# Gate by logits, and split one-pass products in the first expert of a mixture layer

**Trace summary.** The page is one execution under the profiler, slowest core; times in us unless marked ns, Lnnn a source line. Parts: engine busy times, 40 slices in busy tenths (PEclk is TensorE's granted clock), DMA queues, the critical chain, the costliest instruction groups (busy, mean ns, idle before and its releaser), DMA issues.

```text
span 246.9 us, 4999 instructions
## 1 busy us (share of the span) xinstructions
PE 236.1 (96%) x1914; PEld 202.1 (82%) x1914; DVE 140.3 (57%) x356; ACT 112.0 (45%) x255; POOL 60.3 (24%) x91
## 2 busy tenths in 40 slices
PE   7999999999999999999899599999999999999993
PEld 6899767787787787678765598899998999999992
DVE  3688666545444454552338985322447766776672
ACT  1468621442332323241050100845952887878860
POOL 2559453334443333333130001511300000000000
PEclk9999999999999999999999979999999999999998
DMA  5976000000000000039351405071026588888501
GB/s 153 329 263 208 3 4 0 3 0 3 0 3 0 4 0 3 0 83 317 124 173 11 162 0 170 5 294 43 4 100 241 167 261 262 288 261 304 164 3 46
DMA packets 20863, 27.51 MB, mean 111 GB/s; under 512 B 5464, under 2 KB 16480, under 8 KB 20832
## 3 DMA queue, kind: packets, MB, share of 16 engines
q1 hardware_dynamic: 20624, 27.02, 33.3%
q10 hardware_dynamic: 208, 0.09, 0.1%
HBM read 26.84 MB, written 0.26 MB: 110 GB/s over the span
## 4 chain that ended last, share of the span: by engine, by line
PE 82%; DVE 10%; DMA 3%; ACT 1%; issue 1%; POOL 1%; SPq 1%; DVEq 0%; ACTq 0%
PE bank L724 12%; PE bank L1083 10%; PE bank L715 10%; PE bank L1157 9%; PE bank L774 6%; PE bank L753 5%; PE bank L739 5%; PE bank L1024 3%; PE bank L1051 3%; PE bank L684 3%; DVE kv L1767 3%; PE bank L1058 3%; PE bank L1031 3%; PE bank L988 2%; DMA keys<-in_ctx 2%; PE bank L1013 2%
## 5 line engine op out<-in xcount | busy, mean ns | idle before, releaser
L573 POOL TENSOR_SCALAR p_sb<-p_sb,rrec 128x320 f32<-128x320 f32 x32 | 34.4, 1087 | 52.9 <-DVE rrec L1598 52.9
L1287 ACT ACTIVATE p_sb<-s_sb,nmax_s 128x320 f32<-128x320 f32 x32 | 17.7, 555 | 39.9 <-DVE nmax_s L1584 39.9
L1083 PE MATMUL bank<-xg,eW 128*128 128x128 f32 x224 | 26.2, 275 | 0.0
L1083 PEld LDWEIGHTS bank<-xg,eW 128*128 128x128 f32 x224 | 25.6, 192 | 0.3 <-issue 0.3
L1609 DVE COPY v_ctx<-bank 128x512 f32<-128x512 f32 x16 | 11.1, 692 | 22.8 <-PE bank L724 22.8
L1584 DVE CUSTOM_DVE_ANT_0 s_sb<-bank,neg_mask 128x320 f32<-128x320 f32 x32 | 14.4, 488 | 10.5 <-PE bank L739 10.3
L1443 ACT ACTIVATE hT<-bank,vec_cols 128x128 f32<-128x128 f32 x56 | 18.4, 365 | 3.6 <-PE bank L1083 1.6
L715 PE MATMUL bank<-xT_high,Wk_high 128*128 128x256 f32 x80 | 17.7, 302 | 0.5 <-ACT kT L1274 0.5
L1886 DVE TENSOR_TENSOR eW_low<-eW,eW_high 128x2048 fp32r<-128x2048 f32 x7 | 16.0, 2292 | 3.6 <-ACT eW_high L1449 3.6
L1591 DVE COPY pT<-bank 128x384 f32<-128x384 f32 x32 | 16.3, 551 | 3.1 <-PE bank L753 3.1
L1914 DVE TENSOR_TENSOR h_low<-hT,h_high 128x512 fp32r<-128x512 f32 x14 | 9.7, 692 | 11.8 <-ACT h_high L1461 11.8
(11 more groups left out here) (229 smaller groups left out, 492.9 us busy)
## 6 DMA issues: line engine op xcount, KB each, us to landing
eW<-in_L_ffn_W SPq DMA_DIRECT2D x16, 1024.0 KB, 5.2
aW<-in_L_attn_W SPq DMA_DIRECT2D x2, 1024.0 KB, 7.1
Wq<-in_L_xattn_Wq SPq DMA_DIRECT2D x2, 512.0 KB, 6.7
Wk<-in_L_xattn_Wkv SPq DMA_DIRECT2D x2, 512.0 KB, 7.9
keys<-in_ctx SPq DMA_DIRECT2D x4, 256.0 KB, 4.4
Wv<-in_L_xattn_Wkv SPq DMA_DIRECT2D x1, 1024.0 KB, 7.9
Wout<-in_L_xattn_Wout SPq DMA_DIRECT2D x1, 1024.0 KB, 8.7
aWV<-in_L_attn_W_V SPq DMA_DIRECT2D x2, 512.0 KB, 4.8
```

Of the source, the lines that this page charges most:

```text
L573: pool.tensor_scalar(here, here, rrec[:, j:j + 1], None, ALU.mult).then_inc(p_scaled, 1)
L1083: last = pe.matmul(bank[f % 4][:, 0:tokens], eW1[k][:, d, f * P:(f + 1) * P], tokens_in[:, d, :], start=(d == 0), stop=(d == DT - 1))
L1287: act.activation(p_sb[:, b % 2, j, data_cols(b)], s_sb[:, j, :], ACT.Exp, bias=nmax_s[:, j:j + 1], scale=-1.0, accum_out=rsum[:, n:n + 1]) ...
```

**Timings so far.**

| what | value |
|---|---|
| time, median of 3 (lowest to highest) | 249.29 us (248.88 to 250.0) |
| time of the profiled execution | 248.73 us |
| span of its trace | 246.9 us |
| mean granted TensorE clock | 0.989 |
| TensorE products, busy | 236.1 us (96%) |
| VectorE, busy | 140.3 us (57%) |
| ScalarE, busy | 112.0 us (45%) |
| GpSimd, busy | 60.3 us (24%) |
| chain that ended last: PE, DVE, DMA | 82%, 10%, 3% |

**Computes.**

```python
gate = jax.nn.softmax(flat_x @ w_gate.T, axis=-1)
topk_scores, topk_idx = jax.lax.top_k(gate, 2)
cw = (jax.nn.one_hot(topk_idx, 8, dtype=flat_x.dtype) * topk_scores[..., None]).sum(axis=1)
h = jax.nn.gelu(jnp.einsum('td,edh->teh', flat_x, W1) + b1, approximate=False)
y = jnp.einsum('teh,ehd->ted', h, W2) + b2
out = jnp.einsum('ted,te->td', y, cw)
x = x + out            # flat_x is the layer norm of x
```

**Modification.** The two experts of a token are found from the logits (`max` and `max_index` on the PSUM bank) ahead of the exponential. The exponential moves behind the first expert's GELUs on ScalarE, and the weights `cw` are formed late as exp times reciprocal times `chosen`; their transposition (now into bank 2) and its copy `cwT` move behind the picks. The first expert's second layer becomes three one-pass products of high and low parts, as in the other experts. ScalarE rounds `eW2[0]` and `hT`, and VectorE subtracts for the low parts. For tile 1 the parts of `hT` use a free piece of `eW2_low`. The counts of the chosen move ahead of the second half of tile 1's hidden layer.

```diff
+        first_h = ((h_high[:], h_low[:]), (eW2_low[:, 1, :, 0:P], eW2_low[:, 1, :, P:2 * P]))
 # TensorE
             def first_out(tt):
-                for f in range(FT):
-                    pe.wait_ge(eh_act, tt * FT + f + 1)
-                    last = pe.matmul(bank[4 + tt][:, 0:D], hT[:, 0, f, tt * P:(tt + 1) * P], eW2[0][:, f, :],
-                                     start=(f == 0), stop=(f == FT - 1))
+                high, low = first_h[tt]
+                for n, (h, w) in enumerate(((high, eW2_high), (high, eW2_low), (low, eW2_high))):
+                    for f in range(FT):
+                        if f % HALF == 0:
+                            pe.wait_ge(first_w2_low if n == 1 else first_w2_high, f // HALF + 1)
+                            pe.wait_ge(first_h_low if n == 2 else first_h_high, 2 * tt + f // HALF + 1)
+                        last = pe.matmul(bank[4 + tt][:, 0:D], h[:, f, :], w[:, 0, f, :],
+                                         start=(n == 0 and f == 0), stop=(n == 2 and f == FT - 1))
                 return last
...
             first_hidden(1, range(FT // 2))
-            pe.wait_ge(ld_e2[0], 16)
             first_out(0)
-            first_hidden(1, range(FT // 2, FT))
-
-            pe.wait_ge(cw_ready, 1)
+
+            pe.wait_ge(chosen_ready, 1)
             pe.matmul(bank[6][:, 0:NE], until[:], chosen[:, 0, :], start=True, stop=True)
...
-            for tt in range(TT):
-                last = pe.transpose(bank[7][0:NE, tt * P:(tt + 1) * P], cw[:, tt, :], ident[:])
-            last.then_inc(cwt_done, 1)
+            first_hidden(1, range(FT // 2, FT))
             first_out(1).then_inc(ey_done, 1)
             pe.wait_ge(z_split, 1)
             pick_group(0, 0, bank[6])
+            pe.wait_ge(gate_exp, 1)
+            pick_group(0, 1, bank[7])
+            pe.wait_ge(eh_act, 2 * FT)
+            pe.wait_ge(cw_ready, 1)
+            for tt in range(TT):
+                last = pe.transpose(bank[2][0:NE, tt * P:(tt + 1) * P], cw[:, tt, :], ident[:])
+            last.then_inc(cwt_done, 1)
+            turn_pick((1, 2), bank[3])
             pe.wait_ge(cwt_evac, 1)
-            pick_group(0, 1, bank[7])
-            turn_pick((1, 2), bank[3])
             pe.wait_ge(moe_plan_ready, 1)
 # ScalarE
                 read_out_z(1, tt, zT, V_LN2W, V_LN2B)
+                if tt == 1:
+                    for half in range(2):
+                        at = slice(half * HALF, (half + 1) * HALF)
+                        act.wait_ge(ld_e2[0], 16)
+                        act.wait_ge(ao_done, TT)
+                        act.activation(eW2_high[:, 0, at, :], eW2[0][:, at, :], ACT.Copy).then_inc(first_w2_high, 1)
...
             first_gelu(0, range(FT - 2, FT))
+            def high_first(tt):
+                for half in range(2):
+                    at = slice(half * HALF, (half + 1) * HALF)
+                    act.wait_ge(eh_act, tt * FT + (half + 1) * HALF)
+                    act.activation(first_h[tt][0][:, at, :], hT[:, 0, at, tt * P:(tt + 1) * P], ACT.Copy).then_inc(first_h_high, 1)
+
+            high_first(0)
+            first_gelu(1, range(FT))
+            high_first(1)
             act.wait_ge(gate_nmax, 1)
             for tt in range(TT):
                 ins = act.activation(g_exp[:, tt, :], bank[7][:, tt * NE:(tt + 1) * NE], ACT.Exp, bias=g_nmax[:, tt:tt + 1],
                                      accum_out=g_sum[:, tt:tt + 1])
             ins.then_inc(gate_exp, 1)
-            first_gelu(1, range(FT))
 # VectorE
+                half = slice(tt * HALF, (tt + 1) * HALF)
+                if tt == 0:
+                    dve.wait_ge(first_w2_high, 1)
+                    dve.tensor_tensor(eW2_low[:, 0, half, :], eW2[0][:, half, :], eW2_high[:, 0, half, :], ALU.subtract).then_inc(first_w2_low, 1)
                 dve.wait_ge(m2_done, tt + 1)
                 link(dve.tensor_tensor(acc[:, tt, :], bank[(0, 7)[tt]][:, 0:D], resid[:, tt, :], ALU.add))
                 layer_norm(2, tt, z_sb, acc)
+                if tt == 0:
+                    half = slice(HALF, FT)
+                    dve.wait_ge(first_w2_high, 2)
+                    dve.tensor_tensor(eW2_low[:, 0, half, :], eW2[0][:, half, :], eW2_high[:, 0, half, :], ALU.subtract).then_inc(first_w2_low, 1)
+
+            def low_first(tt):
+                high, low = first_h[tt]
+                for half in range(2):
+                    at = slice(half * HALF, (half + 1) * HALF)
+                    dve.wait_ge(first_h_high, 2 * tt + half + 1)
+                    dve.tensor_tensor(low[:, at, :], hT[:, 0, at, tt * P:(tt + 1) * P], high[:, at, :], ALU.subtract).then_inc(first_h_low, 1)
...
             dve.tensor_scalar(g_nmax[:], g_max[:, :, 0], -1.0, None, ALU.mult).then_inc(gate_nmax, 1)
-            dve.wait_ge(gate_exp, 1)
-            link(dve.reciprocal(g_rec[:], g_sum[:]))
-            for tt in range(TT):
-                ins = dve.tensor_scalar(g_prob[:, tt, :], g_exp[:, tt, :], g_rec[:, tt:tt + 1], None, ALU.mult)
-            link(ins)
-            for tt in range(TT):
-                ins = dve.max(top_v[:, tt, :], g_prob[:, tt, :])
-            link(ins)
-            for tt in range(TT):
-                ins = dve.max_index(top_i[:, tt, :], top_v[:, tt, :], g_prob[:, tt, :])
+            for tt in range(TT):
+                ins = dve.max_index(top_i[:, tt, :], g_max[:, tt, :], bank[7][:, tt * NE:(tt + 1) * NE])
             link(ins)
             link(dve.tensor_copy(top_f[:], top_i[:]))
...
-            dve.tensor_tensor(chosen[:], chosen0[:], chosen1[:], ALU.add)
-            link(dve.tensor_tensor(cw[:], cw0[:], cw1[:], ALU.add))
-            dve.sem_inc(cw_ready, 1)
+            link(dve.tensor_tensor(chosen[:], chosen0[:], chosen1[:], ALU.add))
+            dve.sem_inc(chosen_ready, 1)
+            low_first(0)
...
             build_picks(0)
+            build_picks(1)
+            low_first(1)
+            dve.wait_ge(gate_exp, 1)
+            link(dve.reciprocal(g_rec[:], g_sum[:]))
+            for tt in range(TT):
+                ins = dve.scalar_tensor_tensor(out=cw[:, tt, :], in0=g_exp[:, tt, :], scalar=g_rec[:, tt:tt + 1],
+                                               in1=chosen[:, tt, :], op0=ALU.mult, op1=ALU.mult)
+            link(ins)
+            dve.sem_inc(cw_ready, 1)
             dve.wait_ge(cwt_done, 1)
-            dve.tensor_copy(cwT[:], bank[7][0:NE, 0:TOK]).then_inc(cwt_evac, 1)
-            build_picks(1)
+            dve.tensor_copy(cwT[:], bank[2][0:NE, 0:TOK]).then_inc(cwt_evac, 1)
             add_expert(0)
```

More of the change, by code:

```diff
@@ L317, in perceiver_block @@
         g_rec = sb("g_rec", [P, TT])
-        g_prob = sb("g_prob", [P, TT, NE])
-        top_v = sb("top_v", [P, TT, 8])
         top_i = sb("top_i", [P, TT, 8], U32)
         top_f = sb("top_f", [P, TT, 8])
-        cw0 = sb("cw0", [P, TT, NE])
-        cw1 = sb("cw1", [P, TT, NE])
         cw = sb("cw", [P, TT, NE])
@@ L399, in perceiver_block @@
         w2_high_ready, w2_low_ready = sem("w2_high_ready"), sem("w2_low_ready")
+        first_w2_high, first_w2_low = sem("first_w2_high"), sem("first_w2_low")
+        first_h_high, first_h_low, chosen_ready = sem("first_h_high"), sem("first_h_low"), sem("chosen_ready")
         h_high_ready, h_low_ready = sem("h_high_ready"), sem("h_low_ready")
@@ L1833, in _ @@
             for tt in range(TT):
-                dve.tensor_scalar(cw0[:, tt, :], iota_e[:], top_f[:, tt, 0:1], top_v[:, tt, 0:1], ALU.is_equal, ALU.mult)
-                dve.tensor_scalar(cw1[:, tt, :], iota_e[:], top_f[:, tt, 1:2], top_v[:, tt, 1:2], ALU.is_equal, ALU.mult)
                 dve.tensor_scalar(chosen0[:, tt, :], iota_e[:], top_f[:, tt, 0:1], None, ALU.is_equal)
```

**Outcome.** New time over old: 1.0109, so slower.

| | before | changed |
|---|---|---|
| time, median (lowest to highest), 4 executions each | 249.08 us (246.78 to 250.0) | 251.62 us (250.6 to 251.91) |
| span of the trace | 246.9 us | 250.1 us |
| mean granted TensorE clock in it | 0.989 | 0.984 |

The ratio is 1.0109, 95% interval 1.0059 to 1.0158: slower by about 1.1%. All ratios leave out executions more than 1.5% above the fastest of the same kernel; in that later comparison these are three of the twelve (252.19, 253.64 and 253.71 us), and their mean clocks of 0.985, 0.978 and 0.979 are as low as, or lower than, those of the first four.

A forecast was written before the change was run, and what follows sets the result against it. TensorE was taken to set the pace in the first expert's stretch. Terms -1.12 + 1.15 + 0.15 + 0.95 = +1.1 us on 249.29 gave 250.4 us, range 249.2 to 251.7.

The forecast's parts named there:

- The cheaper products: First expert's second layer: 24 one-pass products for sixteen full-precision ones, 3.46 to 2.90 us a tile, two tiles saving 1.12 us.
- The first wait: Before tile 1's second layer: TensorE waits about 1.15 us for the GELUs and first half's copy, 0.15 more for the second.
- The second wait: Before the second biases: VectorE copies cwT (0.41 us), then adds the first expert (0.88 us), idling TensorE about 0.95 us.
- Everything behind shifts with it: After the second biases: all later work is bound by TensorE and shifts by the sum, +1.1 us, to 250.4 us.
- Rounding the weights ahead: On ScalarE, off the path: rounding eW2[0] takes about 1.9 us, against 3.05 us idle before the second tile's first GELU.
- The way to no loss: Tile 1's copies early or overlapping TensorE's tail, addition little delayed: net gain 1.1 us, 248.2 us; faster 0.10, same 0.47.

The follow-up runs named there:

- later comparison: The changed kernel, unedited, run once more beside the one with both waits filled on one chip, 12 executions each: 249.93 us, ratio 1.0054 to the kernel before.
- second wait filled: Changed kernel plus seven unread one-pass products while TensorE waits for the addition of the first expert: 250.05 us, ratio 1.0091.
- both waits filled: Changed kernel plus eight unread products in TensorE's wait for tile 1's rounded values and seven in that for the first expert's addition: 249.75 us, ratio 1.006.
- the first wait filled: Changed kernel plus eight unread one-pass products while TensorE waits for tile 1's rounded hidden values: 251.18 us, median of 4, ratio 1.0134.

**Why the prediction was right in its sum and wrong in its outcome.**

**What the change costs.** The measured 2.5 us (249.08 to 251.62) have two causes. The first, which stands in both traces of this kernel, is two new waits of TensorE, 1.07 and 0.91 us by the trace. They outweigh what the cheaper products give back, 0.58 us for tile 0 (3.46 to 2.88) and 0.31 us for tile 1 (3.46 to 3.15); the remaining 0.1 to 0.2 us are spread over the products between them. In front of expert 1's hidden layer the changed kernel takes 15.91 to 15.93 us where the kernel before took 14.68, in both of its traces: 1.2 us. The forecast had 1.1. The second, and in the first traced execution the larger, is the clock: the hidden layer of expert 1 ran mostly at half clock and took 5.40 us in place of 3.77, 1.6 us more, for which the forecast had nothing.

**The cheaper products: right.** The forecast was 3.46 to 2.90 us for each tile, and 0.15 us more for tile 1, for the copy of its second half. On the chain tile 0 took 2.88 us and tile 1 3.15 us. The copy is not the reason for most of this difference: the fifth product, the first that needs the second half, follows the fourth by 0.17 us in place of 0.12, a delay of 0.05 us. From the start of the first product to the start of whatever comes behind the last, the two tiles take nearly the same, 2.96 and 2.98 us; but tile 0's first product overlaps the one ahead of it, and tile 1's comes out of a wait and counts in full. So this term was near its size for another reason. Rounding the weights ahead cost nothing: ScalarE still had 1.16 us of idle time left.

**The first wait: right.** Tile 1's values are rounded only after its last GELU. A forecast of 1.15 us stands against 1.07 us (last product of the hidden layer until 182.66, first of the second layer from 183.73). So for tile 1 alone the split won nothing; with early weights and the split kept, the total was still 0.17 us over before.

**The second wait: right, and the source of the lasting loss.** The forecast was 0.95 us from VectorE's copy of the transposed weights (0.41 us) and its addition of the first expert (0.88 us), now in a row behind the late transposition. It was 0.91 us. With the weights put back early and everything else kept, the kernel took 248.63 us, ratio 1.0019 (0.9977 to 1.0062), and the stretch shrank by 1.06 us. With plain products and only the weights late, the stretch was 1.09 us over before and the ratio 1.0091 (1.0052 to 1.013). So the move of the exponential and of the weights behind the picks is the harmful part, and the split is close to neutral.

**"Everything behind shifts with it": wrong.** This is the step that failed: the forecast let the work behind the two waits keep its length. Expert 1's hidden layer did not only shift, it grew from 3.77 to 5.40 us, by 1.63 us, since the granted clock stood at 0.50 from 191 to 194.5 us. TensorE had been idle for 2.0 of the 8 us before 190. In the kernel before it had no idle time there and the clock stayed at 1.00. The sum had no term for the clock; 1.2 + 1.63 is 2.8 us of the 3.2 us between the two spans, and the other 0.3 us already stood between the traces at 175 us, ahead of the stage. The first four executions of the changed kernel all had a mean clock of 0.984 or 0.985, as the traced one had, so their median of 251.62 us very likely holds this loss; only one of them was traced, and a mean does not say where the clock fell. The slowdown came to 2.5 us, more than twice the 1.1 us that were forecast. That 251.62 us still lies inside the forecast's range of 249.2 to 251.7 is luck, as nothing in the forecast made room for the clock.

**How often the clock falls: open.** The fall came in one of two traces of the changed kernel, and in one of two in which only the second wait was left idle; it came in none of the others (before, second wait filled, weights early, both waits filled). That fits the two idle times as its cause, and above all the second, but with one trace each it is not shown. The mean clocks of the untraced executions point the same way. A mean of 0.985 or less stands for at least 7 us at half clock, more than the 5.4 us in the trace of the kernel before. It was reached in 15 of the 30 executions that leave the second wait idle (the changed kernel 4 of 4 and 3 of 12, plain products with late weights 6 of 10, the first wait filled 2 of 4), and in 8 of the 80 others (the second or both waits filled 1 of 22, early weights 2 of 10, before 5 of 48). On the chip on which the single edits ran this is 8 of 14 against 4 of 45; on the chip on which the changed kernel ran once more it is 3 of 12 against 4 of 35, no clear difference. The times do not settle it: filling both waits with useless products gave 1.006 (1.0024 to 1.0096), leaving them idle 1.0054 (1.001 to 1.0099). Where the clock did not fall, the changed kernel is slower than before by 1.2 us in the traces and by 1.15 to 1.5 us in the times, about 0.5%.

The Trainium skill, page "TensorE: Matmul & The Clock Gate", section "What's actually happening", says that the clock is either full or half and that the monitor behind it runs freely, not in step with the kernel. By that rule the same kernel may lose these 1.6 us in one execution and not in the next. The traces agree: the clock is 1.00 or 0.50 in them, in stretches that hold no change between the two, and the same kernel with the same two waits had 5.40 us in one trace and 3.77 us in the other.

**The way to no loss.** The forecast named copies that come early and an addition with little delay, for 248.2 us. Neither happened. The loss went only when the weights were moved back, and the gain did not come even then: the stretch was still 0.17 us longer than before.

**What to carry to other kernels.**

When a small result is made later, follow the engine that uses it. Here VectorE's 1.3 us of copy and addition had been hidden behind TensorE's picks, and moved to the end of the chain where TensorE waits for a bank. A split into high and low parts needs its rounding done while products of another tile still run; for the last tile there is nothing left to hide it, so its gain is spent. In a stretch in which TensorE was never idle, give each new wait a second price: what the next products cost at half the clock, with a chance, and widen the range by that much.

**What the runs showed of the hardware.**

Idle times of about 1 us can be followed by a fall of the clock. In the trace with plain products and late weights, TensorE stood still for 0.9 us, and its next products (32, about 3.8 us at full clock) took 5.40 us. After the same wait in another trace it stayed at full clock. The longer idle time of 2.8 us near 140 us, which every kernel has, was not always followed by one either: three of the eight traces show no fall behind it.

Changing ScalarE's function cost a table load of 1.28 us and no more at this place: the copy ahead of it ended at 184.10, the load began at 184.12 and the exponential at 185.42 us. Moving the exponential added no load: in both kernels one stands ahead of it and one ahead of the GELUs behind it. The Trainium skill, page "ScalarE: Activation LUTs", section "What ACT_TABLE_LOAD costs", gives 1283 ns for the load, with which the trace agrees, and a further drain up to about 2.66 us in all, which does not show on either side of this load.
